# Two groups of chunks in one transfer, and another order of the closing products, in a factorisation-machine kernel

## The edit

Nine transfers now bring two groups each, as 128 rows of 16928 bytes, packed in DRAM without padding. The ring has three slots of two groups. The first two groups and the last four come by single transfers. The first transfer holds the first two chunks; the second holds group 1, the weights of the four single chunks, and a 32x32 identity for each of four row blocks. The chunk with 84 rows left is now the last of the four single ones and moves 84 rows. The squares have two buffers in place of four. GpSimd counts the second groups of the pairs in one semaphore, and makes the summed squares of the single chunks' factors. TensorE's loop picks the slot by comparing a register. At the end the PSUM tile of the groups is copied once and its four row blocks are added by an identity product into a 128x128 tile, to which the single chunks are added directly; the first layer is four products instead of sixteen; the last group's square products come one chunk at a time after the last single chunk, three ahead of the first layer and one behind it.

```diff
-STRIDE = -(-ROW // P) * P
-RING = 4
-LAPS = 6
-
-
-GROUPS = LAPS * RING
+
+PAIR = 2 * ROW
+RING = 3
+LAPS = 4
+PAIRS = LAPS * RING
+GROUPS = 2 * PAIRS
+SINGLE_PAIRS = 2
+
+
 HEAD = 2
 ENDS = 4
 assert (GROUPS - 1) * GROUP + HEAD + ENDS == CHUNKS
 
+END_ROWS = (P,) * (ENDS - 1) + (D - (CHUNKS - 1) * P,)
+
 SHARE = XW * 5 // 8
 
 
-EARLY = RING - 1
+EARLY = 1
...
+FIRST = HEAD * B + GW
+EXTRA = ENDS * W + QUAD
+END_W = RING * PAIR
+FOLD = END_W + ENDS * W
...
-        sq = sb("sq", [P, RING, XW])
-        fsq = sb("fsq", [P, RING, GROUP * E])
-
-        gz = sb("gz", [P, RING, GROUP * ROWS])
+        part = sb("part", [P, ENDS - 1, B])
+        sq = sb("sq", [P, 2, XW])
+        fsq = sb("fsq", [P, 2, GROUP * E])
+
+        gz = sb("gz", [P, 2, GROUP * ROWS])
...
+        def pair_row(r, a, b):
+
+            at = (r - 1) % RING * PAIR
             return xw[:, at + a:at + b]
+
+        def slot_row(g, a, b):
+            return pair_row(g // 2, g % 2 * ROW + a, g % 2 * ROW + b)
...
+        whole = sums[:, BLOCK:2 * BLOCK]
+
+        def h1_quarter(q):
+            return h1[:, q * B:q * B + BLOCK]
...
-            sp.dma_start(xw[:, END_W + ENDS * W - FIRST:END_W + ENDS * W], first).then_inc(loaded[0], 16)
-            for n in range(1, GROUPS):
+            sp.dma_start(slot_row(0, ROW - FIRST, ROW), first).then_inc(loaded[0], 16)
+            sp.dma_start(xw[:, END_W - ROW:END_W + EXTRA], second).then_inc(second_loaded[0], 16)
+            for n in range(1, PAIRS):
+                r = n % RING
                 if n >= RING:
-                    sp.wait_ge(embedded, n - RING + 1)
-                    sp.wait_ge(act_squared, n - RING + 2)
-                    sp.wait_ge(dve_squared, n - RING + 2)
-                sp.dma_start(slot_row(n % RING, 0, ROW), groups[n - 1, :, 0:ROW]).then_inc(loaded[n % RING], 16)
-            for t in range(ENDS):
-                sp.dma_start(xe[:, t, :], ends[t]).then_inc(end_loaded[t], 16)
+                    used = 2 * (n - RING + 1)
+                    sp.wait_ge(embedded, used)
+                    sp.wait_ge(act_squared, used + 1)
+                    sp.wait_ge(dve_squared, used + 1)
+                k = n - (PAIRS - SINGLE_PAIRS)
+                if k < 0:
+                    sp.dma_start(pair_row(r, 0, PAIR), pairs[n - 1]).then_inc(loaded[r], 16)
+                else:
+                    sp.dma_start(pair_row(r, 0, ROW), singles[2 * k]).then_inc(loaded[r], 16)
+                    sp.dma_start(pair_row(r, ROW, PAIR), singles[2 * k + 1]).then_inc(second_loaded[k + 1], 16)
+            for t, rows in enumerate(END_ROWS):
+                sp.dma_start(xe[0:rows, t, :], ends[t, 0:rows, :]).then_inc(end_loaded[t], 16)
...
+            pool.wait_ge(second_loaded[0], 16)
+            pool.sem_inc(seconds, 1)
+
+            f = factors(end_weights)
+            nc.gpsimd.tensor_tensor(fsqe[:, :, :], f, f, ALU.mult).then_inc(end_fsq, 1)
+            for step, half in enumerate((8, 4, 2, 1)):
+                pool.wait_ge(end_fsq, step + 1)
+                nc.gpsimd.tensor_tensor(fsqe[:, :, 0:half], fsqe[:, :, 0:half], fsqe[:, :, half:2 * half],
+                                        ALU.add).then_inc(end_fsq, 1)
+            pool.wait_ge(end_fsq, 5)
+            nc.gpsimd.tensor_scalar(ge[:, 0:ENDS], fsqe[:, :, 0], -0.5, None, ALU.mult).then_inc(end_g, 1)
+            for n in range(1, PAIRS - SINGLE_PAIRS):
+                pool.wait_ge(loaded[n % RING], (n // RING + 1) * 16)
+                pool.sem_inc(seconds, 1)
...
-                for r in range(RING):
-                    act.wait_ge(loaded[r], (lap + 1) * 16)
-                    act.wait_ge(squares_used, lap * RING + r + 1)
-                    nc.scalar.activation(sq[:, r, 0:SHARE], samples(r, 0, SHARE), ACT.Square).then_inc(act_squared, 1)
-
-            for t in (1, 2):
-                act.wait_ge(end_loaded[t], 16)
-                nc.scalar.activation(sqe[:, t, :], xe[:, t, :], ACT.Square).then_inc(end_squared, 1)
+                for g in range(2 * RING):
+                    if g % 2 == 0:
+                        act.wait_ge(loaded[g // 2], (lap + 1) * 16)
+                    else:
+                        act.wait_ge(seconds, lap * RING + g // 2 + 1)
+                    act.wait_ge(squares_used, lap * 2 * RING + g + 1)
+                    nc.scalar.activation(sq[:, g % 2, 0:SHARE], slot_row(g, 0, SHARE), ACT.Square).then_inc(act_squared, 1)
+
+            act.wait_ge(embedded, GROUPS)
+            nc.scalar.copy(emb_sb[:, :], emb[:, :]).then_inc(groups_copied, 1)
+            act.wait_ge(end_loaded[1], 16)
+            nc.scalar.activation(sqe[:, 1, :], xe[:, 1, :], ACT.Square).then_inc(end_squared, 1)
             act.wait_ge(embedded, GROUPS + 1)
-            for q in range(TILES):
-                nc.scalar.copy(emb_sb[:, quarter(q)], emb[:, quarter(q)]).then_inc(emb_copied[q], 1)
-            for q in (2, 3):
-                act.wait_ge(h1_done, q + 1)
-                nc.scalar.activation(h1_sb[:, quarter(q)], h1[q][:, 0:BLOCK], ACT.Relu).then_inc(h1_relu[q], 1)
+            nc.scalar.copy(whole_sb[:, :], whole).then_inc(whole_copied, 1)
+            act.wait_ge(end_loaded[3], 16)
+            nc.scalar.activation(sqe[0:END_ROWS[3], 3, :], xe[0:END_ROWS[3], 3, :], ACT.Square).then_inc(end_squared, 1)
+            act.wait_ge(h1_done, 1)
+            for q in (1, 3):
+                nc.scalar.activation(h1_sb[:, quarter(q)], h1_quarter(q), ACT.Relu).then_inc(h1_relu[q], 1)
             act.wait_ge(par_loaded, 16)
-            for k in (0, 1):
-                act.wait_ge(h2_done, 2 * k + 2)
-                nc.scalar.activation(h2_sb[:, pair(k)], h2_bank[k][:, 0:BLOCK], ACT.Relu, bias=b2).then_inc(h2_relu, 1)
+            act.wait_ge(h2_done, 2)
+            nc.scalar.activation(h2_sb[:, couple(0)], h2_bank[0][:, 0:BLOCK], ACT.Relu, bias=b2).then_inc(h2_relu, 1)
...
             def scaled(out, a, t, b, op):
                 return nc.vector.scalar_tensor_tensor(out=out, in0=a, scalar=ge[:, t:t + 1], in1=b, op0=ALU.mult, op1=op)
 
+            dve.wait_ge(end_g, 1)
             dve.wait_ge(end_loaded[0], 16)
-            dve.wait_ge(end_g, 1)
             scaled(part[:, 0, :], xe[:, 0, :], 0, xe[:, 0, :], ALU.mult).then_inc(part_done, 1)
+            dve.wait_ge(end_loaded[2], 16)
+            scaled(part[:, 2, :], xe[:, 2, :], 2, xe[:, 2, :], ALU.mult).then_inc(third_scaled, 1)
             dve.wait_ge(end_squared, 1)
             dve.wait_ge(part_done, 1)
             scaled(part[:, 1, :], sqe[:, 1, :], 1, part[:, 0, :], ALU.add).then_inc(ends_added, 1)
-            dve.wait_ge(end_loaded[3], 16)
-            scaled(sqe[:, 3, :], xe[:, 3, :], 3, xe[:, 3, :], ALU.mult).then_inc(last_squared, 1)
-            for q in (0, 1):
-                dve.wait_ge(h1_done, q + 1)
-                nc.vector.tensor_scalar(h1_sb[:, quarter(q)], h1[q][:, 0:BLOCK], 0.0, None, ALU.max).then_inc(h1_relu[q], 1)
+            dve.wait_ge(h1_done, 1)
+            for q in (0, 2):
+                nc.vector.tensor_scalar(h1_sb[:, quarter(q)], h1_quarter(q), 0.0, None, ALU.max).then_inc(h1_relu[q], 1)
 
             dve.wait_ge(par_loaded, 16)
             dve.wait_ge(sums_done, 1)
                                     ALU.mult, ALU.add).then_inc(line_done, 1)
             dve.wait_ge(line_done, 1)
             nc.vector.tensor_tensor(s2[:, :], sums[:, 0:BLOCK], line[:, :], ALU.mult).then_inc(s2_done, 1)
+            dve.wait_ge(h2_done, 4)
+            nc.vector.tensor_scalar(h2_sb[:, couple(1)], h2_bank[1][:, 0:BLOCK], b2, 0.0, ALU.add, ALU.max).then_inc(h2_relu, 1)
...
-            def emb_products(r):
+            def emb_products(r, g):
+
+                g += 2 * r
                 for c in range(GROUP):
-                    last = add(emb[QUAD * c:QUAD * c + W, :], slot_row(r, XW + c * W, XW + (c + 1) * W),
-                               samples(r, c * B, (c + 1) * B))
+                    last = add(emb[QUAD * c:QUAD * c + W, :], slot_row(g, XW + c * W, XW + (c + 1) * W),
+                               slot_row(g, c * B, (c + 1) * B))
                 return last
 
-            def square_products(r):
+            def square_products(g):
                 for c in range(GROUP):
-                    last = add(emb[QUAD * c:QUAD * c + ROWS, :], squares_weights(r, c), sq[:, r, c * B:(c + 1) * B])
+                    last = add(emb[QUAD * c:QUAD * c + ROWS, :], squares_weights(g, c), sq[:, g, c * B:(c + 1) * B])
                 return last
 
             pe.wait_ge(rest_zeroed, 1)
             pe.wait_ge(squares_used, EARLY)
-            with pe.Fori(0, LAPS) as lap:
-                for r in range(RING):
-                    pe.wait_ge(act_squared, lap * RING + r + 1)
-                    pe.wait_ge(dve_squared, lap * RING + r + 1)
-                    pe.wait_ge(g_done, lap * RING + r + 1)
-                    square_products((r - 1) % RING).then_inc(squares_used, 1)
-                    pe.wait_ge(loaded[r], (lap + 1) * 16)
```

(219 more changed lines are left out.)

## The computation

```python
def reference(x, W_lin, b_lin, factors, W1, b1, W2, b2, W3, b3):
    x_reg = x @ W_lin.T + b_lin                 # (512, 1)
    emb = x @ factors                           # (512, 16), factors is (12500, 16)
    sum_squared = square(emb.sum(axis=1))
    squared_sum = (square(x) @ square(factors)).sum(axis=1)
    h = relu(emb @ W1.T + b1)                   # W1 is (128, 16)
    h = relu(h @ W2.T + b2)                     # W2 is (64, 128)
    dnn_out = h @ W3.T + b3
    out = x_reg + 0.5 * (sum_squared - squared_sum)[:, None] + dnn_out
    return (0.5 + sigmoid(out) * 5.0).squeeze()
```

## The kernel as it stood

| what | value |
|---|---|
| device time, median of 3 runs (lowest to highest) | 74.46 us (74.33 to 74.47) |
| device time of the profiled execution | 74.4 us |
| its span | 72.6 us |
| TensorE busy (matmul) | 57.4 us, 79% of the span |
| VectorE busy | 37.4 us, 51% |
| ScalarE busy | 35.3 us, 49% |
| mean granted TensorE clock | 1.0 of full speed |
| bytes moved | 26.69 MB, 368 GB/s over the span |
| share of the DMA engines' time, hardware queue | 89.5% |
| chain that ended last | DMA 59%, DVE 17%, PE 17% |

### One profiled run, no edit

The page is one execution under the profiler, slowest core; times in us unless marked ns, Lnnn a source line. Parts: engine busy times, 40 slices in busy tenths (PEclk is TensorE's granted clock), DMA queues, the critical chain, the costliest instruction groups (busy, mean ns, idle before and its releaser), DMA issues.

```text
span 72.6 us, 1415 instructions
## 1 busy us (share of the span) xinstructions
PE 57.4 (79%) x523; PEld 11.0 (15%) x523; DVE 37.4 (51%) x87; ACT 35.3 (49%) x37; POOL 2.1 (3%) x8
## 2 busy tenths in 40 slices
PE   0799978779779777977977887797797789799940
PEld 0212101010110100101010010111101001034910
DVE  4655562474375257347436635733753562489520
ACT  5262562464266257336526624633652572486630
POOL 7400000000000000000000000000000000000000
DMA  1999999999999999999999999999999999993000
GB/s 13 345 399 424 424 424 429 410 429 424 415 420 434 410 420 420 424 420 415 420 429 415 415 420 424 424 415 420 424 415 424 429 410 420 387 409 100 0 0 1
DMA packets 4185, 26.69 MB, mean 368 GB/s; under 512 B 468, under 2 KB 600, under 8 KB 1240
## 3 DMA queue, kind: packets, MB, share of 16 engines
q1 hardware_dynamic: 4184, 26.67, 89.5%
HBM read 26.66 MB, written 0.00 MB: 367 GB/s over the span
## 4 chain that ended last, share of the span: by engine, by line
DMA 59%; DVE 17%; PE 17%; issue 2%; ACT 0%; DVEq 0%; SPq 0%
DMA xw<-groups 59%; PE emb L277 14%; DVE sq L248 8%; DVE fsq L221 2%; DVE gz L246 2%; PE fin L277 2%; DVE sq L228 2%; PE h L328 1%; DVE ones L225 1%; DVE line L267 1%; DVE s L270 0%; ACT sig L216 0%; DVE zeros L223 0%; PE sums L277 0%; DVE y L272 0%
## 5 line engine op out<-in xcount | busy, mean ns | idle before, releaser
L200 ACT ACTIVATE sq<-xw 128x1280 f32<-128x1280 f32 x24 | 30.5, 1270 | 32.3 <-PE emb L277 27.5
L277 PE MATMUL emb<-sq,gz 128*18 128x512 f32 x200 | 27.2, 614 | 10.3 <-DVE sq L248 9.7
L277 PE MATMUL emb<-xw 128*17 128x512 f32 x192 | 26.0, 615 | 0.3
L248 DVE TENSOR_TENSOR sq<-xw 128x768 f32<-128x768 f32 x24 | 22.8, 949 | 0.0
L221 DVE SCALAR_TENSOR_TENSOR fsq<-xw 128x64 f32<-128x64 f32 x24 | 5.4, 225 | 28.1 <-PE emb L277 25.9
L277 PEld LDWEIGHTS emb<-sq,gz 128*18 128x18 f32 x200 | 4.2, 96 | 31.9 <-ACT sq L200 30.7
L277 PEld LDWEIGHTS emb<-xw 128*17 128x17 f32 x192 | 3.4, 96 | 22.5 <-DMA xw<-groups 20.8
L246 DVE TENSOR_REDUCE gz<-fsq 128x4 f32<-128x64 f32 x24 | 5.3, 222 | 0.8
L281 PE MATMUL sums<-zeros 32*128 32x128 bf16 x1 | 0.3, 284 | 1.8 <-DVE pick L227 1.8
L193 ACT ACT_TABLE_LOAD x1 | 1.3, 1283 | 0.7 <-PEq L410 0.7
L277 PE MATMUL emb<-xe,xw 128*17 128x128 f32 x32 | 1.4, 274 | 0.0
(11 more groups left out here) (42 smaller groups left out, 13.0 us busy)
## 6 DMA issues: line engine op xcount, KB each, us to landing
xw<-groups SPq DMA_DIRECT2D x23, 1058.0 KB, 8.8
xe<-ends SPq DMA_DIRECT2D x4, 256.0 KB, 9.3
xw<-first SPq DMA_DIRECT2D x1, 580.0 KB, 3.5
par<-params SPq DMA_DIRECT2D x1, 102.0 KB, 9.3
out<-y SPq DMA_DIRECT2D x1, 2.0 KB
```

What stands on the lines that cost most here:

```text
L200: nc.scalar.activation(sq[:, r, 0:SHARE], samples(r, 0, SHARE), ACT.Square).then_inc(act_squared, 1)
L248: nc.vector.tensor_tensor(sq[:, r, SHARE:XW], x, x, ALU.mult).then_inc(dve_squared, 1)
L277: return nc.tensor.matmul(acc, weights, data, start=False, stop=True, skip_group_check=True)
```

## On the chip

The edit saved 1.0% of the run time.

| | before | after |
|---|---|---|
| device time, median (lowest to highest), 4 runs each on one chip | 74.41 us (74.33 to 74.47) | 73.66 us (73.58 to 73.73) |
| device time of the profiled execution | 74.4 us | 73.73 us |
| its span | 72.6 us | 71.9 us |

The ratio of after to before is 0.9899, 95% interval 0.9887 to 0.9911: faster by 0.75 us.

What follows compares the result with a forecast made beforehand. The prediction took the stream of transfers to bound the kernel. From 74.46 us it took 0.17 (bytes), 0.2 (rows) and 0.25 (tail), and added 0.3 (lag): 74.1 us, range 73.2 to 74.9.

Steps and rivals of the forecast that it cites:

- The stream bounds the kernel: Transfers: TensorE waits for each group's landing; groups land 2.58 us apart, while a group's products take 2.1 us.
- Longer rows bring 0.2 us: Stream of transfers: measured rates spoke against a gain from longer rows; 0.2 us was allowed for the whole stream.
- The tail is 0.1 to 0.4 us shorter: Behind the last landing: first layer saves 0.6 us, added products take some back; net 0.1 to 0.4 us less.
- 0.3 us of lag at the last group, because pairs land whole: TensorE at the last landing: pairs' products start late, leaving some 0.3 us of lag that delays copy and fold.
- The compares could cost the slack and make it slower: TensorE's loop: register compares use up 0.45 us of slack per group, giving 75.2 us; chance of slower 0.28.
- The bytes are worth 0.17 us: Stream: about 70 KB fewer bytes, 84 rows replacing a padded chunk, against the added identity; 0.17 us less.

## Looking back

### Why the prediction was right in its direction and wrong in its size

The forecast was 74.1 us, 0.36 us less than before; measured were 73.66 against 74.41 us, 0.75 us less. The main cause is the length of the rows in the nine pair transfers. With nothing changed but those rows cut back to 8464 bytes, in the same nine transfers, the kernel took 74.36 us beside 74.33 us for the kernel before (ratio 0.9999), and pairs landed 5.135 us apart in place of 5.054 us. In that kernel the two groups of a pair also lay apart and padded in DRAM; with short rows, no padding and two transfers a pair the pace was the same, 5.136 us, so it is the row and not the packing.

- **The stream bounds the kernel.** Right. The DMA engines were full before and after. The last group landed 0.87 us earlier, of which the longer rows of nine pairs account for 0.73 us (9 times 0.081 us). The last single chunk, whose products wait for its landing, came 0.56 us earlier.
- **Longer rows bring 0.2 us.** This is the step that failed: the term was there, and its size was less than a third of what came. The forecast took single chunks of 256 KB in 2048-byte rows as 0.62 to 0.70 us, found a range of rates that held that of long rows, and concluded that the row hardly matters. Three of these intervals together, 63.70 to 65.65 us, are 0.65 us a chunk, 403 GB/s against 420, which does show a cost per row; but an estimate from these two rates gives only 4 ns a row and 0.3 us for nine pairs. Measured over eight pairs it is 10 ns a row on each engine, 0.73 us in all.
- **The tail is 0.1 to 0.4 us shorter.** At the lower end of that. From the last chunk's landing to the end of y it took 4.26 us in place of 4.36 us, 0.10 us less where the sum had 0.25. The first layer took 0.43 us of the chain in place of 0.97 us, but what stands around it, from the last landing to the end of y, took 0.44 us more.
- **0.3 us of lag at the last group, because pairs land whole.** The reason was wrong, and the term was worth nothing. TensorE had caught up: the third of the four single groups was started as it landed, at 60.27 us. The last one was started 0.68 us after its landing was known, and with the compares and branches taken out of TensorE's loop this idle time was gone. But it did not delay the end: TensorE waited again, until 65.67 us, for the last single chunk, and from there to the end of y it took 4.20 to 4.22 us with the compares and without them.
- **The compares could cost the slack and make it slower.** They did not. The pairs kept the stream's pace with them, 5.05 us apart against 5.06 us without, and the one place where they stood open, the 0.68 us, was not on the way to the end. The rival that made the kernel slower by them (75.2 us) did not come about.
- **The bytes are worth 0.17 us.** The profile shows 0.08 MB less. No run isolates it.

With 0.73 us for the rows in place of 0.2 us, the forecast's sum would have given 73.6 us, close to the 73.66 us measured, but partly by luck: its 0.3 us for a lag stands where 0.31 us was lost in another way, between the landing of the last group (0.87 us earlier than before) and that of the last single chunk (0.56 us earlier).

Without the compares the kernel was not faster but slower, 74.81 us: a 16 KB packet of instructions came at 52.7 us into the stream and took 1.06 us of one DMA engine, and the landings behind it came 1.0 to 1.6 us late.

A small part stays open: with short rows in both, a pair's worth of bytes took 5.136 us in the new layout and 5.158 us in the kernel before (41.26 us for 16 groups), 0.022 us that neither the padding in DRAM nor the number of transfers explains. Open too is where the stream lost the 0.31 us over the four single chunks.

### What to carry to other kernels

Where the DMA engines are full, count rows as well as bytes: a fixed cost of 10 ns a row on each engine was 3% of a row of 8464 bytes, and rows twice as long in three quarters of the stream gave 0.73 us. Read such a cost from sums over many intervals, and settle it with a kernel that changes the rows and leaves the transfers. And before an idle time is priced, look for a later wait behind it: the 0.68 us in front of the last group's products were real and cost nothing, because the engine then waited for a transfer that landed later. A chain that names only products can hide such a wait. A change of a loop's code can also move the packets that bring instructions: here, with the loop written out, one came 12.5 us earlier, into the full stream, and the kernel was 1.2 us slower.

### What the runs showed of the hardware that was not expected

- Transfers into 64 partitions ran at half rate: pairs of the same bytes and the same 16928-byte rows landed 10.2 us apart (17.70, 27.95 us) in place of 5.05, with the DMA engines busy all the time and 212 GB/s in place of 430. In the median one row took 1324 ns in place of 631.
- Behind an instruction packet of 0.02 MB in a saturated stream, 1.06 us long, one engine was 1.3 us behind the others, and it did not catch up before the stream's end.
- Twice as many transfers of more than 1 MB did not change the pace: 5.136 us a pair with two, 5.135 us with one.
